# A two-layer perceiver block: squares of the queries on GpSimd, keys turned earlier, unread matmuls taken out, and a new order of the weight products

## The chip, the cores and the metric

The kernel runs on one core of a Trainium2 chip. Its time is that of one launch in microseconds, the median of three runs. Five engines work beside each other, each with its own instruction stream: TensorE (PE, matrix products and transposes, into the PSUM memory), VectorE (DVE), ScalarE (ACT), GpSimd (POOL) and SyncE (SP, here only for issuing transfers). They wait for each other through semaphores.

## The reference, cut to what matters

The input `x` has 64 sequences of 32 rows of 256 values (2048 rows), the context 64 sequences of 257 rows of 64.

```python
x = x + xattn0(layernorm(x), ctx)     # layer 0: cross attention on the context
x = x + attn0(layernorm(x))           # 16 query heads, one key and value head of 128
x = x + ffn0(layernorm(x))            # 16 blocks of 64, the best 4 of each row are kept
x = x + xattn1(layernorm(x), ctx)     # layer 1: attention on a latent of 64, with rotation
x = x + attn1(layernorm(x))           # 16 heads of 16, 4 groups of keys
x = x + moe(layernorm(x))             # one of 8 experts for each row

def attn0(x):                         # the part that the change touches most
    xn = layernorm(x) * g_norm
    q = xn @ Wq                       # 2048 x 2048, 16 heads of 128
    k, v = split(xn @ Wkv)            # one head of 128 each
    q, k = 4 * l2norm(16 * q), 4 * l2norm(k)     # l2norm(t) = t * rsqrt(sum(t*t) + 1e-12)
    p = softmax(q @ k.T)              # within a sequence of 32 rows
    return layernorm((p @ v) @ Wout) * g_out
```

## The kernel before

The 2048 rows are 16 tiles of 128 rows; a tile holds four sequences. The rows stay in on-chip memory throughout. The layers are written as one stage behind another, each a block with a stream for every engine and a barrier at its end, at which all engines meet: loading, cross attention (`small_attention`, line 191), shared-key attention (`shared_key_attention`, line 517), feed-forward (`block_routed_ffn`, line 827), a stage that multiplies weights of the next layer together (`fold_weights`, line 1014), latent attention (line 1203), the second use of `small_attention`, routing (`route_tokens`, line 1599) and the experts.

The order within a stage is written by hand: a `step(i, ...)` for each engine says what it does at step i, for tiles i-2 to i+2 at once, and `run_steps` writes the first and last steps out and puts the middle ones (i = 2 to 13) into a loop of two steps. So each engine's order is fixed, and a wait holds all that stands behind it on its engine. The steps with an even i are called even tiles below, the others odd.

One step of the shared-key attention on TensorE: the scores of tile i from its turned queries and keys (line 610) and the squared norms of its queries as a product of ones with the squares (line 615); then the queries of tile i+1 in four groups of 512 columns (line 577), with the transposes of tile i+2 (line 584) behind the second group; then the weighing of tile i-1's values (line 623), the turning of tile i+1's normalised keys (line 603), the fourth group of queries, keys and values (lines 591, 598), and the output product of tile i-1 (line 629, 16 products of 256 columns). ScalarE copies each group of queries from PSUM (line 675) and writes their squares from PSUM (line 677), takes the exponentials (line 701), and copies the turned keys and the weighed values. VectorE turns scores and norms (lines 758, 759), and takes the reciprocal roots of 18 numbers a row in a chain of dependent small operations (class `Root`, lines 165 to 182): 16 query norms of tile i, the key norm of tile i+1 and the deviation of the output of tile i-2. From these it makes the normalised keys of tile i+1 (line 782), the scaled scores of tile i (line 777), the sum into x (lines 798, 800) and the softmax. GpSimd has nothing to do in this stage.

In several places TensorE multiplies constants into a PSUM region that nobody reads (`keep_busy`): at the start of the two `small_attention` uses (lines 247 and 351), at the start of the shared-key attention (line 635), of the feed-forward (line 924), and of the routing (line 1650), once in each tile of the routing loop (line 1656), and 32 products at the end of the routing. The fold of weights has three kinds of products: `out_weights` (line 1071, 256 columns each), `first_products` (line 1080, 64 columns), then `second_products` and `third_products` (lines 1088 and 1096, 64 columns), which need the copies of what went before.

Of the kernel before, what the change touches and what calls it, by code (L numbers as in the profile page):

```python
# [8 lines left out]
ALU = mybir.AluOpType  # L9
ACT = mybir.ActivationFunctionType  # L10
# [180 lines left out]
def small_attention(nc, name, scope, moments, x_sb, consts, ident, ident16, causal16, made, loaded, cross, w,  # L191
# [46 lines left out]
    with nc.Block() as block:  # L238

        @block.tensor  # L240
        def _(pe):
# [106 lines left out]

            def keep_busy(products):
                for n in range(products):  # L350
                    nc.tensor.matmul(ps_o[:, :], ident, consts[:, 0:512], start=True, stop=True)

            if not cross:
                keep_busy(5)
            run_steps(pe, step, -2, TILES, 2, TILES - 3)
# [161 lines left out]
def shared_key_attention(nc, name, scope, moments, x_sb, consts, ident, loaded, wq, wkv, wo, g_out):  # L517
# [45 lines left out]
    with nc.Block() as block:  # L563

        @block.tensor
        def _(pe):
# [3 lines left out]
            def queries(t, u, g):  # L570
                if g == 0:
                    pe.wait_ge(s["xnT_ready"], t + 1)
                wait_count(pe, s["squares_ready"], 4 * t + g - 1)
                for h in range(PER):
                    head = PER * g + h
                    for c in range(KC):
                        last = nc.tensor.matmul(ps_q[g % 2][:, h * P:(h + 1) * P], wq[:, c, head * DH:(head + 1) * DH],  # L577
                                                xnT[u][:, c, :], start=(c == 0), stop=(c == KC - 1))
                last.then_inc(s["q_made"], 1)
# [52 lines left out]

            def keep_busy(products):
                for n in range(products):
                    nc.tensor.matmul(ps_out[:, :], ident, consts[:, 0:512], start=True, stop=True)

            keep_busy(3)
            pe.wait_ge(s["ones_ready"], 1)

            def step(i, u, live):  # L640
# [7 lines left out]
                if live(1):  # L648
                    queries(i + 1, 1 - u, 2)
                if live(2):  # L650
                    pe.wait_ge(s["xnT_ready"], i + 3)
# [4 lines left out]
                if live(1):  # L656
                    turn_keys(i + 1)
                    queries(i + 1, 1 - u, 3)
# [10 lines left out]
        def _(act):  # L669
# [3 lines left out]
            def queries_out(t, g):  # L673
                act.wait_ge(s["q_made"], 4 * t + g + 1)
                nc.scalar.copy(qT[:, :, g, :].rearrange("p b (h q) -> p h b q", h=PER),  # L675
                               ps_q[g % 2][:, :].rearrange("p (h b q) -> p h b q", h=PER, b=TB)).then_inc(s["q_ready"], 1)
                nc.scalar.activation(qT_squared[:, :, g, :].rearrange("p b (h q) -> p h b q", h=PER),
                                     ps_q[g % 2][:, :].rearrange("p (h b q) -> p h b q", h=PER, b=TB), ACT.Square)\
                  .then_inc(s["squares_ready"], 1)

# [46 lines left out]

            run_steps(act, step, -2, TILES, 2, TILES - 3)

        @block.vector  # L730
        def _(dve):
# [74 lines left out]
            def step(i, u, live):  # L806
# [6 lines left out]
                if live(-2) or live(0) or live(1):  # L813
                    all_roots(i, live)
                if live(1):
                    normalise_keys(i + 1)
                if live(0):
                    scale(i)
                if live(-2):
# [7 lines left out]
def block_routed_ffn(nc, name, scope, moments, x_sb, consts, ident, loaded, wr, br, w1, w2, sel16, background=None):  # L827
# [26 lines left out]
    with nc.Block() as block:  # L854
# [4 lines left out]
        def _(pe):  # L859
# [61 lines left out]

            def keep_busy(products):
                for n in range(products):
                    nc.tensor.matmul(ps_out[:, :], ident, consts[:, 0:512], start=True, stop=True)

            keep_busy(8)
            run_steps(pe, step, -1, TILES, 2, TILES - 2)
# [86 lines left out]
def fold_weights(nc, name, scope, moments, consts, ident, loaded, raw, a_w, b_w, lastT, last_roped, early, tables_d, ctx_d):  # L1014
# [17 lines left out]
    with nc.Block() as block:  # L1032
# [29 lines left out]
        def _(pe):  # L1062
# [36 lines left out]

            for pair in range(2):  # L1100
                for n in range(2):
                    out_weights(pair, n)
            for g in range(2):
                out_weights(2 + g, 0)
                first_products(g, range(0, half // 2))
                out_weights(2 + g, 1)
                first_products(g, range(half // 2, half)).then_inc(s["r1_made"], 1)
            for g in range(2):
                second_products(g)
            for g in range(2):  # L1110
                third_products(g)
            pe.wait_ge(s["last_ready"], 2)
# [486 lines left out]
def route_tokens(nc, name, scope, moments, x_sb, consts, ident, loaded, router_w, rows_all, tokens, position, slot_expert,  # L1599
# [16 lines left out]
    ps_logits, ps_before, ps_counts = pb("ps_logits"), pb("ps_before"), pb("ps_counts")  # L1616
    ps_unread = pb("ps_unread")
    names = ("xn_ready turned xnT_ready logits_made exps_ready chosen counted placed ones_ready tokens_ready prob_ready "
# [3 lines left out]
    with nc.Block() as block:  # L1622
# [7 lines left out]
        def _(pe):  # L1630
# [16 lines left out]

            def keep_busy(products):
                for n in range(products):
                    nc.tensor.matmul(ps_unread[:, :], ident, consts[:, 0:512], start=True, stop=True)  # L1650

            keep_busy(4)
            for t in range(TILES + 1):
                if t < TILES:
                    turn(t)
                    nc.tensor.matmul(ps_unread[:, 0:256], ident, consts[:, 0:256], start=True, stop=True)
                if t >= 1:
                    route(t - 1)
# [5 lines left out]
            nc.tensor.matmul(ps_before[:, 0:flat], consts[:, C_BEFORE:C_BEFORE + P], chosen, start=True, stop=True).then_inc(s["counted"], 1)  # L1664
            keep_busy(32)

# [527 lines left out]
```

## Time and profile before

| what | value |
|---|---|
| median of 3 runs | 1330.27 us (1328.76 to 1331.7) |
| the profiled execution's own time | 1330.27 us |
| its span in the trace | 1328.5 us |
| mean granted TensorE clock | 0.966 |
| TensorE busy | 1229.7 us, 93% of the span |
| TensorE's weight loads | 948.6 us (beside the matmuls) |
| VectorE, ScalarE, GpSimd busy | 762.6, 522.9 and 226.8 us |

Stages by the span's clock, in us: shared-key attention 157 to 476, feed-forward 480 to 630, fold 630 to 668, latent attention 670 to 987, second small attention to 1122, routing 1124 to 1181, experts 1183 to 1328. The granted clock is told as a share of full speed: at 1.00 TensorE runs at 2.4 GHz, at 0.50 at 1.2 GHz. A timeline row begins with its start and its duration; a row with a count (x8) is a run of instructions; brackets give the idle time of the engine before it and what ended it. "PEld" is TensorE's loading of weights, "SPq" the queue of SyncE.

### The profile page before, as it was taken

How to read it: one execution, taken by the hardware profiler on the slowest of the kernel's cores; microseconds unless marked ns; L12 is line 12 of the kernel's file. 1: busy time of each engine (PE TensorE's matmuls, PEld its weight loads, DVE VectorE, ACT ScalarE, POOL GpSimd, SP SyncE). 2: the span in 40 equal slices, each digit the busy share in tenths (PEclk: the TensorE clock that was granted, in tenths of full speed). 3: DMA queues.
4: the chain of work that ended last, by engine and by line, in shares of the span. 5: the costliest groups of instructions: out<-in, count | busy, mean ns of one | idle time of the engine just before them, and what ended most of it. 6: DMA issues, size and time to landing. Idle time of an engine off the chain costs nothing. (4 is left out here: it accounts for less than half of the span.)

```text
span 1328.5 us, 33055 instructions
## 1 busy us (share of the span) xinstructions
PE 1229.7 (93%) x12863; PEld 948.6 (71%) x12864; DVE 762.6 (57%) x1938; ACT 522.9 (39%) x1506; POOL 226.8 (17%) x297
## 2 busy tenths in 40 slices
PE   3999899999999779999979999999869998999997
PEld 1777588878888558888967777777548886646664
DVE  3788655444554445554248888888829997302221
ACT  0666354334443211221046555556506663112221
POOL 0400000000000000000145455555200000132222
PEclk9999999999999889999679999999989998889999
DMA  8200000000000057000102111111165001022221
GB/s 263 91 0 0 1 1 1 0 0 0 0 0 0 1 128 204 0 0 0 33 10 51 51 45 34 41 48 49 34 216 182 0 0 46 31 73 36 41 45 14
DMA packets 54225, 58.80 MB, mean 44 GB/s; under 512 B 12176, under 2 KB 46096, under 8 KB 53520
## 3 DMA queue, kind: packets, MB, share of 16 engines
q1 hardware_dynamic: 50080, 53.67, 14.2%
q0 software_dynamic: 4080, 4.22, 1.6%
q8 instruction: 46, 0.75, 0.2%
q14 instruction: 19, 0.16, 0.0%
HBM read 48.38 MB, written 10.41 MB: 44 GB/s over the span
## 5 line engine op out<-in xcount | busy, mean ns | idle before, releaser
L1452 ACT ACTIVATE xattn_exps<-xattn_ps_s,xattn_top 128x256 f32<-128x256 f32 x256 | 117.8, 475 | 76.9 <-DVE xattn_top L1517 76.9
L577 PEld LDWEIGHTS attn_ps_q<-attn_xnT,w_b_q 128*128 128x128 f32 x1024 | 118.8, 193 | 12.6 <-issue 12.6
L629 PE MATMUL attn_ps_out<-w_b_o,attn_oT 128*128 128x256 f32 x512 | 116.7, 387 | 9.0 <-ACT attn_oT L697 5.5
L577 PE MATMUL attn_ps_q<-attn_xnT,w_b_q 128*128 128x128 f32 x1024 | 123.4, 277 | 0.0
L629 PEld LDWEIGHTS attn_ps_out<-w_b_o,attn_oT 128*128 128x128 f32 x512 | 98.3, 195 | 24.2 <-issue 6.4
L1042 POOL TENSOR_TENSOR fold_last_cos<-raw_last,all_consts 64x64 f32<-64x64 f32 x1 | 0.3, 313 | 576.2 <-POOLq L854 576.2
L675 ACT COPY attn_qT<-attn_ps_q 128x512 f32<-128x512 f32 x64 | 38.0, 594 | 148.2 <-PE attn_ps_q L577 148.2
L1524 DVE STREAM_TRANSPOSE xattn_expsT<-xattn_exps 128x1024 f32<-128x1024 f32 x64 | 79.5, 1241 | 21.9 <-ACT xattn_exps L1452 21.9
L1514 DVE TENSOR_REDUCE xattn_raw_top<-xattn_ps_s 128x4 f32<-128x1024 f32 x64 | 77.8, 1215 | 16.2 <-PE xattn_ps_s L1364 15.9
L1389 PE MATMUL xattn_ps_o<-all_d_b,xattn_ctxT 128*128 128x256 f32 x256 | 64.2, 408 | 16.7 <-POOL xattn_ctxT L1293 16.4
L1364 PE MATMUL xattn_ps_s<-xattn_kT,xattn_qT 64*32 64x256 f32 x2048 | 69.5, 381 | 2.9 <-ACT xattn_exps L1452 2.9
L751 DVE BATCH_NORM_STATS2 attn_out_stats<-attn_ps_out 128x6 f32<-128x256 f32 x16 | 6.9, 432 | 113.2 <-PE attn_ps_out L629 113.2
L1389 PEld LDWEIGHTS xattn_ps_o<-all_d_b,xattn_ctxT 128*128 128x128 f32 x256 | 51.0, 204 | 26.8 <-POOL xattn_ctxT L1293 13.5
L1374 PE MATMUL xattn_ps_o<-xattn_expsT,xattn_kv 32*64 32x256 f32 x2048 | 63.3, 380 | 5.2 <-DVE xattn_last_scores L1552 4.0
L1342 PEld LDWEIGHTS xattn_ps_o<-xattn_xnT,all_d_a 128*128 128x128 f32 x512 | 61.3, 196 | 6.2 <-issue 6.2
L1342 PE MATMUL xattn_ps_o<-xattn_xnT,all_d_a 128*128 128x128 f32 x512 | 65.3, 282 | 0.0
L1374 PEld LDWEIGHTS xattn_ps_o<-xattn_expsT,xattn_kv 32*64 32x64 f32 x2048 | 44.5, 131 | 23.6 <-issue 10.6
L902 PE MATMUL ffn_ps_out<-all_c,ffn_masked 128*128 128x256 f32 x256 | 59.7, 380 | 1.6 <-DVE ffn_masked L986 1.6
L885 PE MATMUL ffn_ps_h<-ffn_xnT,all_c 128*128 128x128 f32 x512 | 61.1, 278 | 0.0
L885 PEld LDWEIGHTS ffn_ps_h<-ffn_xnT,all_c 128*128 128x128 f32 x512 | 58.5, 192 | 0.0
L1293 POOL TENSOR_TENSOR xattn_ctxT<-xattn_weighed_sum,xattn_inverse 128x256 f32<-128x256 f32 x64 | 45.0, 733 | 66.4 <-DMA xattn_inverse<-xattn_inverse_rows 66.4
L1871 DVE COPY experts_hT<-experts_ps_h 128x512 f32<-128x512 f32 x23 | 15.9, 691 | 68.4 <-PE experts_ps_h L1818 68.4
(296 smaller groups left out, 2550.6 us busy)
## 6 DMA issues: line engine op xcount, KB each, us to landing
xattn_inverse<-xattn_inverse_rows SPq DMA_DIRECT2D x32, 256.0 KB, 4.1
all_c<-in_ctx SPq DMA_DIRECT2D x64, 64.0 KB, 1.8
moe_gate<-in_f_gate SPq DMA_DIRECT2D x8, 512.0 KB, 8.1
moe_up<-in_f_up SPq DMA_DIRECT2D x8, 512.0 KB, 7.6
moe_down<-in_f_down SPq DMA_DIRECT2D x8, 512.0 KB, 10.3
sorted_x<-all_zeros SPq DMA_DIRECT2D x1, 2944.0 KB, 13.7
experts_x_in<-sorted_x SPq DMA_DIRECT2D x23, 128.0 KB, 2.4
all_x<-in_x SPq DMA_DIRECT2D x4, 512.0 KB, 9.2
```

Of the source, the lines that this page charges most:

```text
L577: last = nc.tensor.matmul(ps_q[g % 2][:, h * P:(h + 1) * P], wq[:, c, head * DH:(head + 1) * DH], xnT[u][:, c, :], start=(c == 0), stop=(c ...
L629: last = nc.tensor.matmul(ps_out[:, 0:DIM], oT[:, h, :, :].rearrange("p b q -> p (b q)"), wo[:, h, :], start=(h == 0), stop=(h == HEADS - 1))
L885: last = nc.tensor.matmul(ps_h[half][:, j * P:(j + 1) * P], w1[:, c, f * P:(f + 1) * P], xnT[:, c, :], start=(c == 0), stop=(c == KC - 1))
L902: last = nc.tensor.matmul(ps_out[:, 0:DIM], masked[u][:, f, :], w2[:, f, :], start=(f == 0), stop=(f == chunks - 1))
L1293: last = nc.gpsimd.tensor_tensor(ctxT[:, :, b, :], weighed_sum[:, :, b, :], inverse[:, b, :].rearrange("p (m q) -> p m q", q=SEQ), ALU.mult)
L1342: last = nc.tensor.matmul(ps_q[part][:, n * P:(n + 1) * P], a_w[:, c, m * P:(m + 1) * P], xnT[:, c, :], start=(c == 0), stop=(c == KC - 1))
L1364: last = nc.tensor.matmul(ps_s[g % 2][SEQ * b:SEQ * b + SEQ, 512 * odd + nkeys * n:512 * odd + nkeys * (n + 1)], qT[u][rows, b, 2 * g + n, :],
L1374: nc.tensor.matmul(ps_o[b][64 * odd:64 * odd + 64, 0:DIM], kv[u][rows, j, :], expsT[u][rows, :, odd, :, j, :], start=(j == 0), stop=False, ...
L1389: last = nc.tensor.matmul(ps_out[:, 0:DIM], ctxT[:, m, :, :].rearrange("p b s -> p (b s)"), b_w[:, m, :], start=(m == 0), stop=(m == pairs ...
L1452: nc.scalar.activation(exps[g % 2][:, nkeys * k:nkeys * (k + 1)], ps_s[g % 2][:, nkeys * k:nkeys * (k + 1)], ACT.Exp, bias=top[u][:, n:n + ...
L1514: nc.vector.tensor_reduce(of_group(raw_top), ps_s[g % 2][:, :].rearrange("p (o m n) -> p o m n", o=2, m=2), X_AXIS, ALU.max, negate=True). ...
L1524: nc.vector.transpose(expsT[u][:, g, :, :, :, :].rearrange("p o m j q -> p (o m j q)"), exps[g % 2][:, :])\
```

## The change

It has five parts.

1. In the shared-key attention the squares of the queries are no longer written by ScalarE from PSUM, but by GpSimd, as a product of the copied queries with themselves, in a stream of its own. TensorE's next queries wait for the copy (`q_ready`) where they waited for the squares.
2. TensorE turns the keys of tile i+1 directly behind the third group of queries, ahead of the waits for the turned tile i+2 and the turned scores, and ahead of the weighing.
3. VectorE scales the scores of tile i ahead of normalising the keys of tile i+1.
4. All unread products are taken out but those of the cross attention.
5. The fold has another order of its products.

```diff
 def queries(t, u, g):                                  # TensorE
-    wait_count(pe, s["squares_ready"], 4 * t + g - 1)
+    wait_count(pe, s["q_ready"], 4 * t + g - 1)
...
 def step(i, u, live):                                  # TensorE
                 if live(1):
                     queries(i + 1, 1 - u, 2)
+                    turn_keys(i + 1)
                 if live(2):
                     pe.wait_ge(s["xnT_ready"], i + 3)
                 if live(0):
                     pe.wait_ge(s["scores_out"], i + 1)
                 if live(-1):
                     weigh(i - 1, 1 - u)
                 if live(1):
-                    turn_keys(i + 1)
                     queries(i + 1, 1 - u, 3)
...
 def queries_out(t, g):                                 # ScalarE
-    nc.scalar.activation(qT_squared[:, :, g, :].rearrange(...), ps_q[g % 2][:, :].rearrange(...), ACT.Square)\
-      .then_inc(s["squares_ready"], 1)
...
+        @block.gpsimd
+        def _(pool):
+            def step(i, u, live):
+                for g in range(GROUPS):
+                    pool.wait_ge(s["q_ready"], 4 * i + g + 1)
+                    nc.gpsimd.tensor_tensor(qT_squared[:, :, g, :], qT[:, :, g, :], qT[:, :, g, :], ALU.mult)\
+                      .then_inc(s["squares_ready"], 1)
+
+            run_steps(pool, step, 0, TILES - 1, 0, TILES - 1, 1)
...
 def step(i, u, live):                                  # VectorE
+                if live(0):
+                    scale(i)
                 if live(1):
                     normalise_keys(i + 1)
-                if live(0):
-                    scale(i)
...
-            keep_busy(3)                               # shared-key attention; 5 second attention, 8 feed-forward, 4 routing
...
                     turn(t)                            # routing
-                    nc.tensor.matmul(ps_unread[:, 0:256], ident, consts[:, 0:256], start=True, stop=True)
...
-            keep_busy(32)                              # end of the routing
...
-            for pair in range(2):                      # fold
-                for n in range(2):
-                    out_weights(pair, n)
             for g in range(2):
-                out_weights(2 + g, 0)
+                out_weights(g, 0)
                 first_products(g, range(0, half // 2))
-                out_weights(2 + g, 1)
+                out_weights(g, 1)
                 first_products(g, range(half // 2, half)).then_inc(s["r1_made"], 1)
-            for g in range(2):
-                second_products(g)
-            for g in range(2):
-                third_products(g)
+            second_products(0)
+            for n in range(2):
+                out_weights(2, n)
+            second_products(1)
+            third_products(0)
+            for n in range(2):
+                out_weights(3, n)
+            third_products(1)
```

TensorE's order in one step of the loop of the shared-key attention, before (`attn_ps_q` are the queries, `attn_ps_kv` the keys and values, `attn_ps_o` everything in between, `attn_ps_out` the output):

```order
L577 MATMUL attn_ps_q<-attn_xnT,w_b_q 128x128 x16
L584 MATMUL attn_ps_o<-all_consts,attn_xn 128x128 x2
L577 MATMUL attn_ps_q<-attn_xnT,w_b_q 128x128 x8
L623 MATMUL attn_ps_o<-attn_probsT,attn_v 128x512 x4
L603 MATMUL attn_ps_kv<-all_consts,attn_k_norm 128x128
L577 MATMUL attn_ps_q<-attn_xnT,w_b_q 128x128 x8
```

And with the change:

```order
L571 MATMUL attn_ps_q<-attn_xnT,w_b_q 128x128 x16
L578 MATMUL attn_ps_o<-all_consts,attn_xn 128x128 x2
L571 MATMUL attn_ps_q<-attn_xnT,w_b_q 128x128 x8
L597 MATMUL attn_ps_kv<-all_consts,attn_k_norm 128x128
L617 MATMUL attn_ps_o<-attn_probsT,attn_v 128x512 x4
L571 MATMUL attn_ps_q<-attn_xnT,w_b_q 128x128 x8
```

The turning of the keys (line 603, now 597) has moved ahead of the four weighing products.

VectorE's order in the same step, from the end of the root chain on, before:

```order
L171 TENSOR_SCALAR attn_root_work<-attn_root_work 128x18
L172 TENSOR_TENSOR attn_root_work<-attn_root_work 128x18
L782 TENSOR_SCALAR attn_k_norm<-attn_ps_kv,attn_root_work 128x128
L777 TENSOR_TENSOR attn_scaled<-attn_scores,attn_root_work 128x512
L788 TENSOR_REDUCE attn_total<-attn_exps 128x16
```

And with the change:

```order
L171 TENSOR_SCALAR attn_root_work<-attn_root_work 128x18
L172 TENSOR_TENSOR attn_root_work<-attn_root_work 128x18
L773 TENSOR_TENSOR attn_scaled<-attn_scores,attn_root_work 128x512
L778 TENSOR_SCALAR attn_k_norm<-attn_ps_kv,attn_root_work 128x128
L784 TENSOR_REDUCE attn_total<-attn_exps 128x16
```

The scaled scores now come first and the normalised keys, for which TensorE waits, second.

TensorE's order in the second part of the fold, before (`fold_ps_r` are the first, second and third products, `fold_ps_b` those of `out_weights`):

```order
L1088 MATMUL fold_ps_r_0<-fold_r_0,raw_cq 128x64 x16
L1088 MATMUL fold_ps_r_1<-fold_r_1,raw_cq 128x64 x16
L1096 MATMUL fold_ps_r_00<-fold_r_0,raw_q 128x64 x8
L1096 MATMUL fold_ps_r_01<-fold_r_0,raw_q 128x64 x8
L1096 MATMUL fold_ps_r_10<-fold_r_1,raw_q 128x64 x8
L1096 MATMUL fold_ps_r_11<-fold_r_1,raw_q 128x64 x8
```

And with the change:

```order
L1079 MATMUL fold_ps_r_0<-fold_r_0,raw_cq 128x64 x16
L1062 MATMUL fold_ps_b<-raw_o,raw_ckv 64x256 x4
L1079 MATMUL fold_ps_r_1<-fold_r_1,raw_cq 128x64 x16
L1087 MATMUL fold_ps_r_00<-fold_r_0,raw_q 128x64 x8
L1087 MATMUL fold_ps_r_01<-fold_r_0,raw_q 128x64 x8
L1062 MATMUL fold_ps_b<-raw_o,raw_ckv 64x256 x4
L1087 MATMUL fold_ps_r_10<-fold_r_1,raw_q 128x64 x8
L1087 MATMUL fold_ps_r_11<-fold_r_1,raw_q 128x64 x8
```

Eight of the 256-column products now stand between the 64-column ones.

## Rows read from the trace of the kernel before

**Rows 1.** Stretches: us, busy PE, PEld, DVE, ACT, POOL (count), clock, DMA share, GB/s:

```profile
157.00:476.00 319.00, 303.77 (x2102) 245.57 (x2102) 158.98 (x547) 122.48 (x288) 0.00 (x0) 0.98 0.00 0
```

**Rows 2.** Groups by shape, same stretch, ScalarE: busy us, mean ns | idle before:

```profile
L675 ACT COPY attn_qT<-attn_ps_q 128x512 f32<-128x512 f32 x64 | 38.0, 594 | 148.2 <-PE attn_ps_q L577 148.2
```

**Rows 3.** Timeline of one odd tile: start us, duration us, engine, line, operation:

```profile
317.31 0.58 ACT L675 COPY attn_qT<-attn_ps_q 128x512 f32<-128x512 f32 x1 [9.79 <-PE attn_ps_q L577]
...
318.06 0.18 DVE L169 SCALAR_TENSOR_TENSOR attn_root_work<-attn_root_work 128x18 f32<-128x18 f32 x1
...
318.28 0.18 DVE L181 TENSOR_TENSOR attn_root_work<-attn_root_work 128x18 f32<-128x18 f32 x1
...
319.10 0.58 ACT L675 COPY attn_qT<-attn_ps_q 128x512 f32<-128x512 f32 x1 [0.70 <-PE attn_ps_q L577]
...
319.76 0.35 DVE L782 TENSOR_SCALAR attn_k_norm<-attn_ps_kv,attn_root_work 128x128 f32<-128x128 f32 x1
...
320.03 0.68 DVE L777 TENSOR_TENSOR attn_scaled<-attn_scores,attn_root_work 128x512 f32<-128x512 f32 x1
...
320.63 0.48 DVE L798 SCALAR_TENSOR_TENSOR attn_out_scaled<-attn_ps_out,attn_out_moments,w_b_gout 128x256 f32<-128x256 f32 x1
...
320.99 1.14 PE L623 MATMUL attn_ps_o<-attn_probsT,attn_v 32*128 32x512 f32 x8
...
321.28 0.57 ACT L675 COPY attn_qT<-attn_ps_q 128x512 f32<-128x512 f32 x1
...
322.06 0.33 PE L603 MATMUL attn_ps_kv<-all_consts,attn_k_norm 128*128 128x128 f32 x1
```

**Rows 4.** Timeline of an even tile:

```profile
227.27 0.35 DVE L782 TENSOR_SCALAR attn_k_norm<-attn_ps_kv,attn_root_work 128x128 f32<-128x128 f32 x1
...
228.06 1.14 PE L623 MATMUL attn_ps_o<-attn_probsT,attn_v 32*128 32x512 f32 x8
```

**Rows 5.** Groups by shape, GpSimd, whole program:

```profile
L1293 POOL TENSOR_TENSOR xattn_ctxT<-xattn_weighed_sum,xattn_inverse 128x256 f32<-128x256 f32 x64 | 45.0, 733 | 66.4 <-DMA xattn_inverse<-xattn_inverse_rows 66.4
...
L1042 POOL TENSOR_TENSOR fold_last_cos<-raw_last,all_consts 64x64 f32<-64x64 f32 x1 | 0.3, 313 | 576.2 <-POOLq L854 576.2
```

**Rows 6.** View of line 1517: shortest, median and longest duration in ns:

```profile
L1517 DVE SCALAR_TENSOR_TENSOR xattn_top<-xattn_last_scores,xattn_raw_top x64: 162/164/626, 681.4 to 959.8; 128x4 f32<-128x4 f32 x64
```

**Rows 7.** Timeline around one long case of line 1517:

```profile
815.73 2.14 POOL L1293 TENSOR_TENSOR xattn_ctxT<-xattn_weighed_sum,xattn_inverse 128x256 f32<-128x256 f32 x3
...
817.27 0.63 DVE L1517 SCALAR_TENSOR_TENSOR xattn_top<-xattn_last_scores,xattn_raw_top 128x4 f32<-128x4 f32 x1
```

**Rows 8.** Timeline of TensorE in the latent attention, idle time in brackets:

```profile
683.60 1.10 PE L1364 MATMUL xattn_ps_s<-xattn_kT,xattn_qT 64*32 64x256 f32 x32 [2.76 <-ACT xattn_exps L1452]
...
696.60 1.99 PE L1374 MATMUL xattn_ps_o<-xattn_expsT,xattn_kv 32*64 32x256 f32 x64 [1.86 <-DVE xattn_last_scores L1552]
```

**Rows 9.** View by stretches: behind the longer idle time, and the fold:

```profile
684.70:688.00 3.30, 3.30 (x17) 3.30 (x17) 2.94 (x5) 3.00 (x14) 1.25 (x2) 0.50 0.00 0
...
630.10:640.20 10.10, 10.10 (x97) 7.76 (x97) 1.28 (x2) 2.34 (x4) 2.46 (x7) 1.00 0.38 106
...
640.30:667.50 27.20, 27.20 (x129) 27.08 (x128) 7.26 (x35) 0.00 (x0) 4.20 (x7) 0.50 0.01 1
```

**Rows 10.** Timeline: first transposes of the attention, then of the feed-forward:

```profile
162.96 0.41 PE L584 MATMUL attn_ps_o<-all_consts,attn_xn 128*128 128x128 f32 x2 [1.89 <-DVE attn_xn L121]
...
484.21 0.41 DVE L121 TENSOR_SCALAR ffn_xn<-all_x,all_moments,all_moments_work 128x256 f32<-128x256 f32 x1
...
488.67 0.38 PE L866 MATMUL ffn_ps_T<-all_consts,ffn_xn 128*128 128x128 f32 x2
```

**Rows 11.** Routing: unread products of the loop, last scatter, next stage's first load:

```profile
L1656 PE MATMUL route_ps_unread<-all_consts 128*128 128x256 f32 x32 | 9.6, 380 | 0.0
...
1176.38 0.96 POOL L1748 DMA_INDIRECT sorted_x<-moe_x_rows_all,moe_tokens_position  x1 [0.30 <-issue]
...
1181.18 0.83 SPq L1777 DMA_DIRECT2D experts_x_in<-sorted_x  x2
```

More of the change, by code:

```diff
@@ L347, in step @@
                     keep_busy(2)
[L349 to L354, printed above, removed]
             run_steps(pe, step, -2, TILES, 2, TILES - 3)
@@ L631, in finish @@
                 last.then_inc(s["out_made"], 1)
-            def keep_busy(products):
-                for n in range(products):
-                    nc.tensor.matmul(ps_out[:, :], ident, consts[:, 0:512], start=True, stop=True)
-            keep_busy(3)
             pe.wait_ge(s["ones_ready"], 1)
@@ L676, in queries_out @@
                                ps_q[g % 2][:, :].rearrange("p (h b q) -> p h b q", h=PER, b=TB)).then_inc(s["q_ready"], 1)
-                nc.scalar.activation(qT_squared[:, :, g, :].rearrange("p b (h q) -> p h b q", h=PER),
-                                     ps_q[g % 2][:, :].rearrange("p (h b q) -> p h b q", h=PER, b=TB), ACT.Square)\
-                  .then_inc(s["squares_ready"], 1)
             def turned_out(t, u):
@@ L920, in step @@
                     route(i + 1)
[L922 to L926, printed above, removed]
             run_steps(pe, step, -1, TILES, 2, TILES - 2)
@@ L1616, in route_tokens @@
     ps_logits, ps_before, ps_counts = pb("ps_logits"), pb("ps_before"), pb("ps_counts")
-    ps_unread = pb("ps_unread")
     names = ("xn_ready turned xnT_ready logits_made exps_ready chosen counted placed ones_ready tokens_ready prob_ready "
@@ L1646, in route @@
                 last.then_inc(s["logits_made"], 1)
[L1648 to L1652, printed above, removed]
             for t in range(TILES + 1):
```

## The prediction

> **What bounds the kernel now.** I read the table of stretches first, the costliest groups second and the timelines third. In the stretch that holds the whole shared-key attention, TensorE is busy for 303.77 of 319 us [rows 1], and in its repeated tile it hardly stops: its rows there have no idle time in brackets [rows 3]. ScalarE waits there for TensorE 148.2 us in front of its copy of the queries [rows 2]. So what ScalarE gives up is worth nothing by itself; a change helps only if TensorE gets less to do or waits less, and hurts as soon as TensorE waits. The profiled execution took 1330.27 us, which is also the median of the three runs (1328.76 to 1331.7), so sums are added to 1330.3.
>
> **The change part by part.**
>
> *Squares on GpSimd.* The 64 squares of 128x512 leave ScalarE. None of GpSimd's rows has this shape. Its two-input product of 128x256 takes 733 ns and that of 64x64 takes 313 ns [rows 5], a slope of (733 - 313)/192 = 2.19 ns an element, so 128x512 is estimated at 0.733 + 256 x 0.00219 = 1.29 us, four of them 5.2 us in a tile of 319/16 = 20 at most. GpSimd has the time. The price lies on VectorE. Line 1517, an operation of 128x4 with two inputs in SBUF, takes 162 to 164 ns mostly, but up to 626 ns [rows 6], and the timeline shows why: it starts at 817.27 while GpSimd's products of line 1293 run from 815.73 to 817.87, and it ends at 817.90, right behind them [rows 7]. A small VectorE operation with two SBUF inputs that begins under a GpSimd product ends with it. The root chain (lines 165 to 182) is made of such operations, at a pitch of 0.22 us, and it runs just where the squares would.
>
> I follow one odd tile [rows 3]. The first copy of queries is done at 317.31 + 0.58 = 317.89. The square then runs from about 318.0 to 319.3. The root step that starts at 318.06 would end at 318.24 and now ends at 319.32: 1.08 late. Its successors run on at their pitch until the second copy is done (319.10 + 0.58 = 319.68); that square runs from 319.8 to 321.1, and catches a step that would have ended at about 320.1: 1.0 more. Together 2.1 us.
>
> The Trainium skill says more than the row ("SBUF — State Buffer", section "Who interferes with whom"): VectorE's second SBUF input goes through ports that it shares with GpSimd, the pair is an exclusive lock held for the whole instruction, and the order of issue decides who waits. The trace agrees in the pair 817.87 and 817.90. By that rule the scale of line 777, too, could be caught, which is the upper bound below; if the rule did not hold for a product of a tile with itself, the lower one.
>
> *Key turn earlier, scale ahead of the key's norm.* TensorE turned the keys (line 603) at 322.06, behind the weighing at 320.99. It now wants them at 320.99. The norm of the keys (line 782) was done at 319.76 + 0.35 = 320.11, a slack of 0.88. In an even tile it is 228.06 - (227.27 + 0.35) = 0.44 [rows 4]. VectorE now does the scale first, which takes 320.63 - 320.03 = 0.60. Delay 0.60 + 2.1 = 2.7, and 0.1 for the hand-over: TensorE waits 2.7 + 0.1 - 0.88 = 1.9 in odd and 2.3 in even tiles, 2.1 on average. All of TensorE's stream stands behind this wait: the weighing, the last queries, the next keys, the output products. The keys of 15 of the 16 tiles are turned behind a scale (the first tile's are not): **+32 us**. Bounds: without any hold the wait is 0.60 + 0.1 - 0.44 = 0.3 in even tiles alone, +2; with a third hold (the square of the third group, whose copy ends at 321.85, ahead of the scale) 1.29 more a tile, 15 x 3.4 = +51. I take 32, because rows 7 show the hold to its end and not a mere slowing.
>
> *TensorE's clock.* Behind an idle time of 2.76 us the clock fell to 0.50 of its full speed for the next stretch; behind one of 1.86 us it did not: 64 matmuls took 1.99 us, where 32 of about that width had taken 1.10 ahead of the fall [rows 8]. A fall lasts 3.3 us and more [rows 9] and costs half of it, 1.7. The new waits of 1.9 to 2.3 lie between those two. I take 7 of 15: **+12** (0 to 15 x 1.7 = 26).
>
> *Unread products.* At the start of this attention TensorE has only them in front of its first transposes, which then waited 1.89 us [rows 10]. Without them TensorE starts idle; one stretch at half clock costs 1.7, and I take **+2** (1 to 3.5, two stretches). The second attention is the same: **+2**. In the feed-forward they are in the way: the normalised tile is ready at 484.21 + 0.41 = 484.62, and the transposes start at 488.67 [rows 10], so 4.0 us come free, but the 4 us and what follows run at half clock. Two cold stretches of 3.4 cost 3.4; I take **-1.3** (-4.0 to 0). In the routing loop the unread products fill TensorE: 32 of 380 ns [rows 11], about 12 us in all and partly beside the others. Without them the loop would be shorter at full clock, but the rest of its matmuls then takes twice as long at half clock, which I put at about the same, and slightly more: **+1** (-2 to +3). Behind the routing 64 unread matmuls hold the barrier. The last scatter is issued at 1176.38 + 0.96 = 1177.34, the next stage's first load at 1181.18 [rows 11]. About 2 us are left after the scatter's landing: **-1.9** (-2.2 to 0).
>
> *Fold.* The same products in another order. It ran at full clock until 640.2 and then 27.2 us at 0.50, TensorE never idle [rows 9]. In full speed these would be 13.6. Mixing wide products between narrow ones might keep the clock up, or make it fall earlier, which costs up to half of the eight us ahead, 4. I take the fall at about the same place: **-0.5** (-13.6 to +4).
>
> The last square of a tile is ready about 1.29 behind its copy, and the output products run meanwhile; only the first two tiles lack these: +1, and about as much comes back where TensorE no longer waits for the weighed values in even tiles: 0.
>
> Sum: 32 + 12 + 2 + 2 - 1.3 + 1 - 1.9 - 0.5 = +45.3, so 1330.3 + 45.3 = **1376 us**. For this case alone the terms' own widths give 1358 to 1394.
>
> **Rivals.**
> A. *Squares don't hold VectorE.* For it: nothing in the root chain's own rows. Against it: rows 6 and 7. Waits of 2 instead of 44 with the falls: 1376 - 42 = 1334.
> B. *The other side: the fold keeps its clock.* One mechanism: 27.2 us at half clock become 13.6 because the wide products now lie between the narrow ones. For it: the fall came where TensorE had gone over to narrow products only, without any idle. Against it: the two long runs of narrow products that stand behind the mixed part remain. With A's attention: 1334 - 13 = 1321. It decides as soon as the waits in the attention cost less than 13 us together; with the holds in force it only gives 1363.
> C. *Waits without falls of the clock*: 1376 - 12 = 1364. For it: 1.86 us idle left the clock alone. D. *A fall at nearly every wait*: 14 instead of 7, 1376 + 12 = 1388.
> E. *A third hold*: 15 x 1.29 = 19 more, 1395. Against it: the third copy ends at 321.85 and the delayed scale starts at about 321.8, ahead of it.
>
> **How the numbers follow.** The main case 0.42, C 0.16, D 0.13, E 0.06, the holds with the fold's gain 0.06, A 0.11, B 0.06. A change of under 0.2% (2.7 us) can't be told from none here. Faster: B and a corner of A, 0.07. Same: the rest of A's lower corner, 0.05. Slower: 0.88. The range: A and B (0.17) stay below it, and what E adds reaches its end: 1348 to 1394.
>
> **What would show it.** Right: GpSimd rows of 128x512 at about 1.3 us, four in a tile; root steps of over 1 us in the chain, two in a tile; an idle time of about 2 us in front of the transpose of the keys, ended by VectorE's key norm; stretches at 0.5 inside the attention, with its stage some 45 us longer; 64 operations fewer on ScalarE and the end not moved by it; the first transposes of the feed-forward some 4 us nearer to the stage's start; the last scatter and the next load closer together. Wrong: root steps that stay at 0.18 under a square (then A), or a fold at full clock (B). The number is wrong by most if the waits are there but fewer than 15, or if the clock falls at each.

## The result, and the profile after

The changed kernel takes 1362.44 us, median of four runs (1360.64 to 1365.62). The kernel before took 1330.99 beside it. The ratio is 1.0242 (95% interval 1.0219 to 1.0265): slower by 31.4 us, where 46 were forecast. The sign and the range were right, and so was the hold of VectorE's root steps; most of the forecast falls of the clock did not come, and the sum was half as large again as the truth.

The page of the changed kernel, its first rows (busy us and share of each engine; then tenths in 40 slices):

```profile
span 1359.6 us, 32882 instructions
...
PE 1194.1 (88%) x12727; PEld 937.0 (69%) x12728; DVE 791.5 (58%) x1938; ACT 494.9 (36%) x1442; POOL 294.1 (22%) x361
...
PEclk9999899999999988999769999999979998559999
```

TensorE is busy for 35.6 us less, since the unread products are gone, and the program is still longer: TensorE went from 93% to 88% busy. ScalarE is busy for 28 us less, and GpSimd for 67 us more, with the same squares.

A whole program's time hides which part did what. The stages meet at barriers, so I read the starts and ends of TensorE's work in each from its timeline and took differences. Each number is the length of one interval in us, in one profiled execution of each kernel:

| interval on TensorE | before | after | difference |
|---|---|---|---|
| shared-key attention, first transposes to last output product | 311.98 | 339.14 | +27.2 |
| from there to the first transposes of the feed-forward | 13.73 | 9.83 | -3.9 |
| feed-forward | 140.12 | 142.25 | +2.1 |
| fold | 37.82 | 40.40 | +2.6 |
| from there to the latent attention | 2.93 | 3.31 | +0.4 |
| latent attention | 315.77 | 314.53 | -1.2 |
| second small attention | 129.75 | 132.12 | +2.4 |
| from there to the first transposes of the routing | 7.77 | 7.07 | -0.7 |
| routing loop | 16.96 | 19.42 | +2.5 |
| token counts to the experts' first transposes | 33.46 | 33.03 | -0.4 |
| experts | 145.11 | 144.76 | -0.4 |

The small rest (the start up to the first transposes, and a wait between two stages) is +0.6. The intervals sum to 31.1, the difference of the two spans.

The large difference first. The timeline of one tile of the shared-key attention after the change, at the place of rows 3 (line 664 is the copy of the queries, 721 GpSimd's square, 773 the scale, 778 the key norm, 597 the key turn, 617 the weighing):

```profile
334.38 0.59 ACT L664 COPY attn_qT<-attn_ps_q 128x512 f32<-128x512 f32 x1 [10.15 <-PE attn_ps_q L571]
...
335.04 1.04 POOL L721 TENSOR_TENSOR attn_qT_squared<-attn_qT 128x512 f32<-128x512 f32 x1 [10.60 <-ACT attn_qT L664]
335.13 0.98 DVE L169 SCALAR_TENSOR_TENSOR attn_root_work<-attn_root_work 128x18 f32<-128x18 f32 x1
...
336.83 1.04 POOL L721 TENSOR_TENSOR attn_qT_squared<-attn_qT 128x512 f32<-128x512 f32 x1 [0.75 <-ACT attn_qT L664]
337.00 0.90 DVE L182 TENSOR_TENSOR attn_root_work<-attn_root_work 128x18 f32<-128x18 f32 x1
...
338.36 0.69 DVE L773 TENSOR_TENSOR attn_scaled<-attn_scores,attn_root_work 128x512 f32<-128x512 f32 x1
338.97 0.34 DVE L778 TENSOR_SCALAR attn_k_norm<-attn_ps_kv,attn_root_work 128x128 f32<-128x128 f32 x1
...
339.37 0.33 PE L597 MATMUL attn_ps_kv<-all_consts,attn_k_norm 128*128 128x128 f32 x1 [1.24 <-DVE attn_k_norm L778]
...
339.63 1.14 PE L617 MATMUL attn_ps_o<-attn_probsT,attn_v 32*128 32x512 f32 x8
```

The first square starts 0.07 us behind the copy's end and runs to 336.08; the root step (one small operation of the chain of reciprocal roots) that starts under it at 335.13 ends at 336.11. The second runs to 337.87; the step caught by it ends at 337.90. Each ends 0.03 us behind the square, as in rows 7. The steps took 0.18, so the two holds cost 0.80 and 0.72. TensorE then sits idle 1.24 us in front of the key turn, and the weighing, which stood at this place before, comes behind it.

The view of one line of the chain, shortest, median and longest in ns; before, all were between 177 and 179. Over the whole attention 30 root steps start under a square, two in each of 15 tiles, and every one of them is held:

```profile
L182 DVE TENSOR_TENSOR attn_root_work<-attn_root_work x57: 177/178/1026, 167.2 to 505.5; 128x18 f32<-128x18 f32 x57
```

### The profile page after: what moved, and what is told of

The parts are those of the page before. It is cut to its first block and busy times, and to the rows that moved or that the text cites. A ratio compares the mean times of both kernels' runs of the same rounds, so it can differ in the third digit from the quotient of the medians.

```text
span 1359.6 us, 32882 instructions
## 1 busy us (share of the span) xinstructions
PE 1194.1 (88%) x12727; PEld 937.0 (69%) x12728; DVE 791.5 (58%) x1938; ACT 494.9 (36%) x1442; POOL 294.1 (22%) x361
## 5 line engine op out<-in xcount | busy, mean ns | idle before, releaser
L721 POOL TENSOR_TENSOR attn_qT_squared<-attn_qT 128x512 f32<-128x512 f32 x64 | 67.1, 1048 | 344.0 <-ACT attn_qT L664 344.0
L571 PE MATMUL attn_ps_q<-attn_xnT,w_b_q 128*128 128x128 f32 x1024 | 127.6, 281 | 0.0
L1773 POOL DMA_INDIRECT out<-experts_y_out,experts_about x23 | 35.8, 1556 | 111.1 <-ACT experts_y_out L1845 109.3
```

The costliest lines, as they stand in the source:

```text
L721: nc.gpsimd.tensor_tensor(qT_squared[:, :, g, :], qT[:, :, g, :], qT[:, :, g, :], ALU.mult)\
```

## The experiments

Each experiment but the last was run once. Since a single execution can differ by one or two falls of the clock in stages that an experiment doesn't touch, I judge each by the interval of its own stage and give the program's time beside it.

**Squares back on ScalarE.** From the changed kernel; TensorE's next queries wait for the squares again:

```diff
...
+                nc.scalar.activation(qT_squared[...], ps_q[g % 2][...], ACT.Square).then_inc(s["squares_ready"], 1)
...
-                    nc.gpsimd.tensor_tensor(qT_squared[:, :, g, :], qT[:, :, g, :], qT[:, :, g, :], ALU.mult)
```

> The kernel with the change, but the squares are ScalarE's again (and TensorE's queries wait for them again). Theory (holds): the 15 waits of 1.04 to 1.66 us in front of the key turn come from two root steps held under a GpSimd square, 1.5 us a tile; without them the key norm is late only by the scale ahead of it (0.60) less the slack (0.88 or 0.44), so the waits fall to 0 to 0.3 us each, their sum from 19.9 to under 3 us, and the attention gets about 20 us shorter: 1362 - 20 - 2 = 1340 us. Rival (order): the waits come from the new order of scale and key turn, and the holds are hidden; then the sum stays above 12 us and the time above 1353.

Measured: 1339.68 us. The attention takes 315.02 us instead of 339.14, and the longest wait left in front of its key turns is 0.15 us. The key turn and the weighing of one tile now come without a wait, and the steps of line 182 are short again:

```profile
342.52 0.33 PE L597 MATMUL attn_ps_kv<-all_consts,attn_k_norm 128*128 128x128 f32 x1
342.78 1.14 PE L617 MATMUL attn_ps_o<-attn_probsT,attn_v 32*128 32x512 f32 x8
...
L182 DVE TENSOR_TENSOR attn_root_work<-attn_root_work x57: 177/178/179, 166.7 to 480.8; 128x18 f32<-128x18 f32 x57
```

Scale first and key turn first are still in it, so they cost next to nothing by themselves. Of the 3.0 us that remain over the kernel before, the cold start explains nearly all: the clock is at half for the attention's first 5.6 us, which costs 2.8. The time is within 1 us of the theory's 1340: **the move of the squares costs 24 of the change's 31 us** where the key turn stands early.

**Key turn behind the weighing again.**

```diff
                     queries(i + 1, 1 - u, 2)
-                    turn_keys(i + 1)
...
                 if live(1):
+                    turn_keys(i + 1)
                     queries(i + 1, 1 - u, 3)
```

> The kernel with the change, but TensorE turns the keys behind the weighing again; squares on GpSimd and scale first stay. Theory (holds, bearable if covered): the weighing covers 1.07 us of the wait, so 0.2 to 0.4 us a tile are left in place of 1.24 and 1.45, sum about 5 us; root steps of 0.9 us stay. Time 1362 - 15 - 2 (restart of the pipeline) = 1345. Rival (the wait only moves to another place, for instance in front of the weighing or the output product): the attention is as long as with the change, 1362.

Measured: 1352.49 us, 7 more than expected. Its TensorE timeline, one tile:

```profile
349.47 1.14 PE L617 MATMUL attn_ps_o<-attn_probsT,attn_v 32*128 32x512 f32 x8
350.99 0.33 PE L597 MATMUL attn_ps_kv<-all_consts,attn_k_norm 128*128 128x128 f32 x1 [0.38 <-DVE attn_k_norm L778]
```

The waits in front of the key turn are what the theory said, 0.17 and 0.38 us in turn, 4.99 in sum. But the attention (325.37) is 10.4 us longer than with the squares on ScalarE (315.02), so half of the loss isn't in them. TensorE's idle time accounts for 5.7 of it: 4.8 in front of the key turn and 0.9 in front of the output product, which waits for ScalarE's copies. The other 4.6 us are in TensorE's busy time. The clock explains about 0.5 of them (it was at half for 16.8 us of the attention against 15.8); that the rest is lost overlap behind the waits is likely and not shown. The excess over the expected time lies partly outside: against the changed kernel the feed-forward of this execution took 2.1 us more and the latent attention 3.4 more, the fold 2.0 less.

**Key norm first.**

```diff
-                if live(0):
-                    scale(i)
                 if live(1):
                     normalise_keys(i + 1)
+                if live(0):
+                    scale(i)
```

> The kernel with the change, but VectorE normalises the keys before it scales the scores, as before. Theory: of the delay of the key norm, 0.60 us is the scale's, so the waits fall from 1.33 to about 0.7 on average, sum 19.9 to about 11; time 1362 - 9 = 1353. Rival (the scale is hidden under the second hold, since the order doesn't matter then): sum unchanged, 1362.

Measured: 1362.89 us, which by the program's time alone would be the rival's number. The interval says otherwise: the attention takes 330.22 us, 8.9 less than with the change, and the waits sum to 10.83 (theory: 11). A tile's key turn:

```profile
350.88 0.33 PE L597 MATMUL attn_ps_kv<-all_consts,attn_k_norm 128*128 128x128 f32 x1 [0.85 <-DVE attn_k_norm L778]
```

The 9 us were lost again in stages that are the same in both kernels: the fold took 43.95 us instead of 40.40, the latent attention 319.49 instead of 314.53, the feed-forward 144.61 instead of 142.25. There the clock fell earlier or once more. That is the spread by which one execution of this program can mislead.

**Only the squares, in the kernel before.**

> The kernel before, with one part of the change: the squares on GpSimd. Orders and unread products are those of before. Theory: the root chain is 1.5 us later a tile, and the turned keys had 0.88 + 1.07 = 1.95 (odd) and 0.44 + 1.07 = 1.51 (even tiles) of room, so TensorE waits 0 to 0.15 us a tile: 1331 to 1333 us. ScalarE's relief gives nothing. Rival (relief of ScalarE matters): under 1328. Rival (the holds cost wherever they fall): 1331 + 15 x 1.5 = 1353.

Its edit is the deletion of ScalarE's square, GpSimd's new stream and the wait of TensorE's queries for the copy, as in the change; nothing else. Measured: 1340.96 us against 1331.06. No relief of ScalarE shows in it, as said, but the cost was missed: the attention takes 325.04 us, 13.1 more than before (the program only 9.9 more, since the experts of this execution took 2.7 us less). The key turn, of which the theory spoke, waits once, 0.52 us; the place of the other waits is another. ScalarE's timeline of a tile:

```profile
345.78 0.38 ACT L680 COPY attn_xnT<-attn_ps_o 128x256 f32<-128x256 f32 x1
348.69 0.63 ACT L698 ACTIVATE attn_exps<-attn_scaled 128x512 f32<-128x512 f32 x1 [2.53 <-DVE attn_scaled L784]
349.23 0.57 ACT L675 COPY attn_qT<-attn_ps_q 128x512 f32<-128x512 f32 x1
349.69 0.27 ACT L690 COPY attn_kT<-attn_ps_kv 128x128 f32<-128x128 f32 x1
349.85 2.06 ACT L694 COPY attn_oT<-attn_ps_o 128x512 f32<-128x512 f32 x4
```

and TensorE's next output product of the same tile:

```profile
352.05 5.20 PE L629 MATMUL attn_ps_out<-w_b_o,attn_oT 128*128 128x256 f32 x23 [0.78 <-ACT attn_oT L694]
```

ScalarE works in the order of its stream. Its exponentials wait for the scaled scores, 2.53 us here (0.47 in the same tile of the kernel before), and the four copies of weighed values stand behind them. The weighing is done at 348.33, the copies end at 351.91, and the output product waits 0.47 and 0.78 us in turn, 9.1 us over 14 tiles. TensorE's idle time in the attention is 9.6 of the 13.1 us longer than before, 8.9 of them in front of this product; the other 3.5 are in its busy time, with the clock at half for 10.2 us as before, and aren't explained. So the held root chain has two ways to TensorE: through the key norm, and through the scaled scores and ScalarE's queue. The forecast knew the first alone. What this run doesn't do is separate relief from hold: no run takes the squares off ScalarE without giving them to GpSimd.

**Only the new order of the fold.** The edit is the last part of the change's diff.

> The kernel before with one part of the change: the new order of the fold's products. With the change the fold took 40.4 us from its first to its last product, before 37.8, since the clock fell 8.2 instead of 10.2 us after its start. Theory (order): fewer wide products at the start bring the fall forward; the fold takes 40 to 41 us here too, and the program 1331 + 2.6 = 1334. Rival (chance of when the stage starts): the fold takes 37.9 as before, 1331. Other rival (the mixed order keeps the clock up): 25 us or less, 1318.

Measured: 1333.64 us against 1329.31 beside it; the fold takes 38.71 us, 0.9 more than before and 1.7 less than with the change. The stretches of its fold (busy us of PE, PEld, DVE, ACT, POOL; clock):

```profile
631.20:640.20 9.00, 9.00 (x89) 7.58 (x87) 2.57 (x4) 1.17 (x2) 0.68 (x3) 1.00 0.42 104
640.40:669.50 29.10, 28.43 (x130) 25.61 (x129) 7.01 (x35) 1.38 (x3) 4.96 (x8) 0.50 0.02 5
```

Neither theory nor rival hits, and the theory's reason fails: the clock fell 10.2 us behind the first product here, as in the kernel before (10.3), and the fold was longer all the same. Over all profiles the picture is: old order 37.82, 37.88 and 37.22 us, with the fall 10.2 to 11.0 us behind the start; new order 38.71 and 38.41 with the fall at 10.2 and 10.6, 40.40 and 40.40 with the fall at 8.3, 43.95 and 44.00 with the fall at 4.0 and 3.9. So the new order was longer in each of its six profiles: by 0.5 to 1.5 us where the clock fell no earlier, by 2.5 to 7 where it fell earlier. Why it falls where it does isn't settled by this, nor where the first part comes from. No profile of the new order kept the clock up.

**Four instead of eight unread products ahead of the feed-forward**, in the kernel before (`keep_busy(8)` becomes `keep_busy(4)`).

> The kernel before, but with 4 instead of 8 unread products at the start of the feed-forward. They end after some 4.3 us, when the first normalised tile is ready. Theory: the first transposes start 3.9 us earlier, as with the change (9.8 instead of 13.7 us behind the attention), and the clock is up by then, so the feed-forward keeps its 140.1 us: 1331 - 3.9 = 1327. Rival: the clock falls at the start as with the change (142.3 us), and only 1.8 are gained: 1329.

Measured: 1328.97 us against 1329.31. The gap before the first transposes is 10.93 instead of 13.73 us: 2.8 gained, not 3.9, because the unread products themselves run partly at half clock:

```profile
481.06 5.81 PE L924 MATMUL ffn_ps_out<-all_consts 128*128 128x512 f32 x8 [5.29 <-PEq L563]
486.70 0.38 PE L866 MATMUL ffn_ps_T<-all_consts,ffn_xn 128*128 128x128 f32 x2
```

The feed-forward keeps its 140.12 us, so the clock is up in time. The attention and the latent attention of this execution were 1.3 us longer each, which hid the gain in the program's time.

**Unread products inside the fold**, in the kernel before. Since the change took such products out, I put some where the clock is at half for 27 us:

```diff
+            def unread(n):
+                if n % 2 == 0:
+                    nc.tensor.matmul(ps_b[0][:, 0:256], ident, consts[:, 0:256], start=True, stop=True)
...
+                pe.wait_ge(s["b_ready"], 4)
                 for n in range(half):                  # second_products; third_products every fourth n
+                    unread(n)
...
```

> The kernel before, with unread products of 128x256 strewn into the second half of the fold, one for every four narrow products (16 in all, 32 matmuls of about 0.22 us at full clock, 7 us). Theory (narrow products let the clock fall): it stays up, 27.6 us become 13.8 + 7 = 21, and the latent attention starts at full clock, 1.7 less: 1331 - 8 = 1323. Rival (it falls all the same): the unread ones cost 14 us at half clock, 1345.

Measured: 1321.55 us against 1329.31. The fold takes 31.71 us instead of 37.82, with this stretch where rows 9 had 27.20 us at 0.50:

```profile
640.70:662.10 21.40, 21.40 (x163) 20.51 (x161) 7.36 (x35) 0.00 (x0) 4.93 (x8) 1.00 0.02 6
```

32 matmuls more, and 6 us less. The theory's 21 for the second half is met. The further 1.7 at the start of the latent attention did not come: its length is 315.79, as before, since the clock was at half at its start, until 668.4 us of this execution (the run of eight matmuls of line 1339 there took 1.91 us, 1.92 before).

**The same with half the width.**

> The kernel before with unread products in the fold, of half the width of the last experiment's (128x128 instead of 128x256, 16 of them). If these still keep the clock up, the fold takes 3.4 us less than the 31.7 us with the wide ones: 28.3, and the program 1318. Rival (they are too little, the clock falls): the fold takes 38 to 42 and the program 1331 to 1335.

Measured: 1331.27 us; the fold takes 44.65. With 128 columns in place of 256, `0:128` in the edit, the clock fell as without:

```profile
643.70:676.00 32.30, 31.24 (x147) 30.93 (x146) 7.36 (x35) 0.21 (x1) 1.67 (x3) 0.50 0.00 1
```

Then the unread products only cost. In all twelve profiles TensorE has no idle time between the first and the last product of the fold, so idle time did not decide it. This is one execution, against two profiles with the wider products.

**GpSimd fills instead of squares.** From the kernel with the squares back on ScalarE, GpSimd gets work of equal length that reads nothing:

```diff
+                    pool.wait_ge(s["q_ready"], 4 * i + g + 1)
...
+                    nc.gpsimd.memset(unused[:, :], 0.0).then_inc(s["unused_set"], 1)    # 128x1024
```

> The kernel with the change and the squares back on ScalarE, plus GpSimd fills of 128x1024 with zeros at the places where its squares stood; nobody reads them. They take about as long as the squares (519 ns for 128x512 in the trace before) and write, but read nothing. Theory (a root step waits only for a GpSimd instruction that reads SBUF): the root steps stay at 0.18 us under a fill, no waits in front of the key turn, 1340 us as with the squares on ScalarE. Rival (any GpSimd instruction holds them): steps of 0.9 us and waits of 1.2 to 1.5 us as with the change, 1362.

Measured: 1343.58 us. The fills take 962 ns each, nearly the squares' 1048, and lie at the same places. The two-input steps (lines 169, 181, 182 and 172) have their mean of 178 ns, and the attention takes 317.1 us, 2.1 more than without fills. Of these steps 63 started under a fill and none was held, where in the changed kernel all 28 that started under a square were (the other two of its 30 held steps are of line 171). So a fill doesn't hold a two-input step and the square does; a GpSimd instruction that reads and isn't such a product was not tried.

A step with one tensor input is another matter. Line 171 has 19 such steps; only one of them started under a fill, 0.04 us behind its start, and it was held:

```profile
L171 DVE TENSOR_SCALAR attn_root_work<-attn_root_work x19: 175/177/943, 168.4 to 483.4; 128x18 f32<-128x18 f32 x19
```

The timeline around it:

```profile
229.42 0.95 POOL L727 MEMSET attn_unused<- 128x1024 f32 x1 [0.81 <-ACT attn_qT L665]
229.46 0.94 DVE L171 TENSOR_SCALAR attn_root_work<-attn_root_work 128x18 f32<-128x18 f32 x1
```

Line 121, the last step of the normalisation (128x256, one tensor input, SBUF to SBUF), shows the same: five of its steps started 0.02 to 0.08 us behind a fill and took 1.02 to 1.07 us instead of 0.37 to 0.41. One of the five:

```profile
310.30 0.95 POOL L727 MEMSET attn_unused<- 128x1024 f32 x1 [2.23 <-ACT attn_qT L665]
310.32 1.07 DVE L121 TENSOR_SCALAR attn_xn<-all_x,all_moments,all_moments_work 128x256 f32 x1
```

So a fill held all six tensor_scalar steps between SBUF tensors that started under one. The key norm (line 784), which reads PSUM, started 14 times under a fill and the sum of the exponentials (line 790) 13 times, and none was held. The held step of line 171 cost TensorE one wait of 0.91 us in front of the key turn.

The Trainium skill ("SBUF — State Buffer", section "Who interferes with whom") has both: a VectorE instruction with two SBUF inputs contends with a GpSimd instruction that reads SBUF, not with one that only writes, and a tensor_scalar can contend on other grounds (under conditions on its operands it may use both ports). The fills agree with the first, and the six steps of lines 171 and 121 with the second.

**The kernel before with both helpful edits.**

> The kernel before with 128x256 unread products in the second half of the fold (16) and 4 instead of 8 at the start of the feed-forward. The parts lie in stages with a barrier between them, so they add up: 6.1 in the fold, 2.8 in front of the feed-forward: 1330 - 6.1 - 2.8 = 1321, with 1 to 3 us either way from where the clock falls in the other stages. Rival (what is gained in one stage is given back by an additional fall elsewhere): 1325 or more.

Measured: 1318.08 us, median of five, against 1327.47. Four executions took 1316.41 to 1321.06 us, and their ratio to the kernel before is 0.9928 (0.9894 to 0.9962), so these four beat both kernels. The fifth took 1336.99 us at a mean granted clock of 0.962, where the others had 0.977 to 0.979, and is slower than the kernel before; it has no trace, so that the clock stays up in the fold is shown for the profiled executions alone. In the profile: fold 31.71 us and gap 11.85; the first is the full gain, the second 1.9 of the expected 2.8, since all of its unread products ran at half clock this time (6.72 us for the 5.81 above).

## Why the prediction was right, and where it was not

*Bound.* TensorE bounds the attention and ScalarE's relief is worth nothing: no run contradicts it. With the squares alone moved nothing was gained; relief without the hold was not run, so for this part the ground stays ScalarE's idle time [rows 2].

*The holds.* The mechanism came out step by step: two root steps a tile, each ending with its square, the key norm late, TensorE idle ahead of the key turn in 15 tiles. The size was off. The square was put at 1.29 us, on a line through 64x64 and 128x256 of products of two different tensors, and took 1.04. So the holds cost 1.52 and not 2.1 us, and the wait was 1.33 us on average (1.04 to 1.66) and not 2.1: 19.9 us and not 32. Added to it are 0.16 us a tile, 2.4 in all, that was not foreseen: without a wait a run of matmuls starts 0.07 us ahead of the end of the one before, which a wait takes away, and behind the key turn the next run starts after 0.26 instead of 0.17 us.

*The clock inside the attention.* This is the term that failed: 7 falls at 1.7 us were taken and one came. It stands behind the longest wait:

```profile
237.09 0.33 PE L597 MATMUL attn_ps_kv<-all_consts,attn_k_norm 128*128 128x128 f32 x1 [1.66 <-DVE attn_k_norm L778]
```

and the stretch behind it:

```profile
237.50:240.90 3.40, 3.40 (x16) 1.91 (x17) 3.02 (x7) 2.26 (x6) 1.04 (x1) 0.52 0.01 2
```

The waits were expected between the two of rows 8 (1.86 no fall, 2.76 a fall) and came out below both. That one fell behind 1.66 while 1.86 had not shows that the length of a wait alone doesn't decide. The forecast's sum was 14 us too high: 10 are this term, 10 the shorter waits with their restart, and the fold (3.5), the tail, the routing and the cold starts took some 6 back.

*Unread products.* Attention start: forecast +2, measured about +3. It is the cold stretch that ends at 169 us (5.7 us at 0.50) and costs 2.9. Second small attention: +2, measured +2.4. Feed-forward: the forecast's own figures, 4.0 earlier and two cold stretches for 3.4, give -0.6 and not the -1.3 that it took; measured -3.9 and +2.1, so -1.8: the clock was at half for the stage's first 5.0 us. Routing: +1, measured -0.7 ahead of the loop and +2.5 in it, so +1.8. The loop at half clock:

```profile
1159.10:1178.60 19.50, 19.39 (x96) 18.92 (x96) 4.84 (x16) 5.96 (x16) 0.00 (x0) 0.50 0.13 42
```

*The tail behind the routing.* -1.9 forecast, -0.4 measured. The step that failed is "about 2 us are left after the scatter's landing". The last scatter now starts 31.94 us later than in rows 11 and the next stage's first load 31.49 later:

```profile
1208.32 0.96 POOL L1732 DMA_INDIRECT sorted_x<-moe_x_rows_all,moe_tokens_position  x1 [0.30 <-issue]
1212.67 0.83 SPq L1761 DMA_DIRECT2D experts_x_in<-sorted_x  x2
```

From the end of its issue to that load 3.4 us pass with nothing on TensorE, 3.8 with the unread products. So only 0.4 us came free; what the other 3.4 us are made of, the scatter's completion or the barrier, no row shows.

*The fold.* -0.5 forecast, with +4 as its upper bound; measured +2.6 (and 0.4 behind it). The step "I take the fall at about the same place" missed in this profile: full clock for 8.2 us instead of 10.1.

```profile
655.90:664.10 8.20, 8.15 (x79) 6.44 (x80) 1.29 (x2) 1.17 (x2) 1.33 (x5) 1.00 0.32 82
664.20:696.40 32.20, 32.14 (x147) 29.26 (x146) 7.67 (x36) 1.19 (x3) 5.54 (x8) 0.50 0.05 13
```

*The rivals.* A, no holds, is out. B, a fold at full clock, came in none of the six profiles of this order. That the clock can stay up there, the unread products showed: 27.2 us became 21.4 with 32 matmuls more. C, waits without falls, at 1364, is the nearest to the 1362 measured, though partly by cancelling: its waits are 10 us too long, and its fold, tail and starts too short. The case that the forecast named as the likeliest had the right kind of wait, 0.8 us too long each, and the wrong clock.

## What to carry to other kernels

GpSimd's idle time isn't free for VectorE: a GpSimd product that reads SBUF holds each small two-input VectorE step that starts under it until it ends, and here even a fill held tensor_scalar steps between SBUF tensors (128x18 and 128x256). So an elementwise operation moved there costs up to its own length wherever VectorE runs a chain that something waits for. Ask which engine bounds the stage before relieving another; here ScalarE had 148 us of idle time at the very place that was relieved. And where TensorE is busy with narrow products at half clock, a few unread ones can pay for themselves, which only a measurement at the place tells: the wider ones did here in the profiled executions, those of half the width did not.

## What the runs showed of the hardware that was not expected

- A product of a 128x512 tile with itself takes 1.04 us on GpSimd, where products of two different 128x256 tensors take 0.73 [rows 5]: less than their line gives (1.29).
- A GpSimd fill of 0.96 us leaves two-input VectorE steps at 0.18 us (63 that started under one); the six tensor_scalar steps between SBUF tensors that started under one were all held, one of 0.18 us for 0.94 and five of about 0.4 for 1.02 to 1.07.
- In the attention the clock fell behind a wait of 1.66 us, and not behind fourteen of 1.04 to 1.46.
- In its second half the fold ran at half clock, and without idle time of TensorE, in all ten profiles without the wider unread products there, and at full clock in both with them.
- Stages that two kernels have in common differ by up to 7 us between single executions (fold in the new order 38.4 to 44.0; latent attention 312.8 to 319.5), by where the clock falls. A part worth a few us is better judged by its own interval than by the program's time.
